# Graph attention with layer norm: x turned in 32 by 32 blocks on VectorE, layer-norm sums in the residual and on ScalarE

## The edit

x comes from DRAM as 32 by 32 blocks, placed so that VectorE's block transpose yields the whole transpose of a graph (with the features in another order, which the weights follow). VectorE turns the graphs of round g+2 during the projections of round g+1, ScalarE makes their high part right behind, and GpSimd their low part, with no PSUM bank in between. x is loaded a second time, into the buffer of the result, in place of GpSimd's copy. The residual's operation also sums its row, and ScalarE sums the squares of the deviations, in place of VectorE's statistics (the last two rounds keep those). The sum of the two kinds of edges and its high part stand after projection 5 in place of the end, and the Gram products wait for the projections in three steps in place of two. The bank xt_ps is renamed turn_s_ps.

```diff
+SQUARES_AFTER = ((), (0,), (1, 2), (3,))
+TURN_AFTER = {1: (0,), 2: (1,), 3: (2,), 4: (3,)}
+SUM_AFTER = 5
...
-        x_nodes = [sb(f"x_nodes{i}", [P, GB, D]) for i in range(2)]
+        x_blocks = sb("x_blocks", [P, GB, J, C, Q])
+        xt_whole = sb("xt_whole", [P, C, GB, N])
...
+            x_rows = x.rearrange("(i r b) (j k) d -> i r k (b j) d", r=2, b=GB, k=Q)
+            x_pairs = x.rearrange("(i r b) n d -> i r n b d", r=2, b=GB)
+            y_pairs = y.rearrange("(i r b) n d -> i r b n d", r=2, b=GB)
+            def load_blocks(rows):
+                for q in range(J):
+                    sp.dma_start(x_blocks[q * Q:(q + 1) * Q].rearrange("p b j c i -> p (b j) (c i)"),
+                                 rows[:, :, q * P:(q + 1) * P]).then_inc(blocks_loaded, 16)
+            load_blocks(x_rows[0, 0])
...
+            sp.wait_ge(x_turned, GB)
+            load_blocks(x_rows[0, 1])
+            sp.dma_start(y_nodes[0], x_pairs[0, 0]).then_inc(y_loaded[0], 16)
+            sp.wait_ge(wot_made, C)
+            sp.dma_start(y_nodes[1], x_pairs[0, 1]).then_inc(y_loaded[1], 16)
...
-            def transfers(g, parity, y_before=None, x_after=None):
+            def transfers(g, parity, y_before=None, x_again=None, x_after=None):
                 if x_after is not None:
+                    sp.wait_ge(x_turned, GB * (g + 2))
+                    load_blocks(x_after)
+                if x_again is not None:
                     for b in range(GB):
-                        sp.wait_ge(x_copied, GB * g + b + 1)
-                        sp.dma_start(x_nodes[parity][:, b], x_after[b]).then_inc(x_loaded[parity][b], 16)
+                        sp.wait_ge(y_stored[b], 16 * (g - 1))
+                    sp.dma_start(y_nodes[parity], x_again).then_inc(y_loaded[parity], 16)
                 if g is not LAST:
                     scale_to_rows(g)
                     coef_to_rows(g)
                 if y_before is not None:
...
-            def turn_x(g, parity, b):
-                pe.wait_ge(x_loaded[parity][b], x_loads(g, parity))
-                for c in range(C):
-                    last = nc.tensor.transpose(xt_ps[:, c], x_nodes[parity][:, b, c * P:(c + 1) * P], ident[:])
-                last.then_inc(xt_made, 1)
...
-                early, late = GRAM_ORDER[:-1], GRAM_ORDER[-1:]
+                early, middle, late = GRAM_ORDER[:-2], GRAM_ORDER[-2:-1], GRAM_ORDER[-1:]
+                pe.wait_ge(t_hi_made, NT * (g + 1) - 2)
+                pe.wait_ge(t_lo_made, NT * (g + 1) - 2)
+                gram(g, parity, 0, early)
+                gram(g, parity, 2, early)
                 pe.wait_ge(t_hi_made, NT * (g + 1) - 1)
                 pe.wait_ge(t_lo_made, NT * (g + 1) - 1)
-                gram(g, parity, 0, early)
-                gram(g, parity, 2, early)
+                gram(g, parity, 0, middle)
+                gram(g, parity, 2, middle)
...
-                if not last:
-                    pe.wait_ge(xt_lo_made, GB * (g + 1))
-                    turn_x(g + 1, 1 - parity, 0)
...
             def split_x(g, parity, b):
-                act.wait_ge(xt_made, GB * g + b + 1)
-                hi_of(xt_hi[parity][:, :, b], xt_ps[:]).then_inc(xt_hi_made, 1)
+                act.wait_ge(x_turned, GB * g + b + 1)
+                hi_of(xt_hi[parity][:, :, b], xt_whole[:, :, b]).then_inc(xt_hi_made, 1)
...
+            def sum_squares(g, parity, b):
+                act.wait_ge(mean_made, g + 1)
+                if b == 0 and g is not FIRST:
+                    act.wait_ge(var_made, g)
+                nc.scalar.activation(deviation[:, b], y_nodes[parity][:, b], ACT.Square, bias=ln_mean[:, b:b + 1],
+                                     accum_out=ln_square[:, b:b + 1]).then_inc(squares_made, 1)
...
-            def iteration(g, parity, first=False, last=False):
-                if not last:
-                    split_x(g + 1, 1 - parity, 0)
-                if not first:
-                    split_k(g - 1)
+            def iteration(g, parity, first=False, turns=True, last=False):
+                if first:
+                    for b in range(GB):
+                        split_x(1, 1, b)
                 copy_pl(g)
                 for b in range(GB):
-                    if not last and b:
-                        split_x(g + 1, 1 - parity, b)
                     if b == 1 and last:
                         exp_g(g)
                     if b == 2 and not last:
...
                     if b == GB - 1 and last:
                         split_k(g, last=True)
                     split_v(g, b)
+                    if not first and not last:
+                        for graph in SQUARES_AFTER[b]:
+                            sum_squares(g - 1, 1 - parity, graph)
                 if last:
                     for b in range(GB):
                         normalise(g - 1, 1 - parity, b)
                 else:
+                    act.wait_ge(v_made, GB * (g + 1))
                     for t in range(NT):
                         split_t(g + 1, t)
                         if t in NORMALISE_AFTER and not first:
                             for b in NORMALISE_AFTER[t]:
                                 normalise(g - 1, 1 - parity, b)
+                        if t in TURN_AFTER and turns:
+                            for b in TURN_AFTER[t]:
+                                split_x(g + 2, parity, b)
+                        if t == SUM_AFTER:
+                            split_k(g)
...
-            def split_x(g, parity, b):
-                dve.wait_ge(xt_hi_made, GB * g + b + 1)
-                lo_of(xt_lo[parity][:, :, b], xt_ps[:], xt_hi[parity][:, :, b]).then_inc(xt_lo_made, 1)
+            def turn_x(g, b, first=False):
+
+                dve.wait_ge(blocks_loaded, 16 * J * (g + 1))
+                if not first:
+                    dve.wait_ge(xt_hi_made, GB * (g - 1) + b + 1)
+                    dve.wait_ge(xt_lo_made, GB * (g - 1) + b + 1)
+                nc.vector.transpose(xt_whole[:, :, b].rearrange("p c (j k) -> p j c k", k=Q), x_blocks[:, b])\
+                    .then_inc(x_turned, 1)
...
             def residual(g, parity, b):
                 dve.wait_ge(o_made, GB * g + b + 1)
-                dve.wait_ge(x_copied, GB * g + b + 1)
-                nc.vector.tensor_tensor(y_nodes[parity][:, b], ring[b][:], y_nodes[parity][:, b], ALU.add)\
-                    .then_inc(resid_made, 1)
+                dve.wait_ge(y_loaded[parity], y_loads(g, parity))
+                nc.vector.scalar_tensor_tensor(out=y_nodes[parity][:, b], in0=ring[b][:], scalar=1.0,
+                                               in1=y_nodes[parity][:, b], op0=ALU.mult, op1=ALU.add,
+                                               accum_out=ln_sum[:, b:b + 1]).then_inc(resid_made, 1)
+            def mean(g):
+                dve.wait_ge(resid_made, GB * (g + 1))
+                if g is not FIRST:
+                    dve.wait_ge(ln_ready, g)
+                nc.vector.tensor_scalar(ln_mean[:], ln_sum[:], -1.0 / D, None, ALU.mult).then_inc(mean_made, 1)
...
+            def layernorm_seed(g):
+                dve.wait_ge(var_made, g + 1)
+                nc.vector.tensor_scalar(ln_var_half[:], ln_var[:], -0.5, None, ALU.mult)
+                nc.vector.tensor_scalar(ln_root[:, 0].bitcast(I32), ln_var[:].bitcast(I32), -0.5, ROOT_MAGIC,
+                                        ALU.mult, ALU.add).then_inc(ln_seed, 1)
             def layernorm_start(g):
-                dve.wait_ge(stats_made, GB * (g + 1))
-                step = 5 * g
+                dve.wait_ge(squares_made, GB * (g + 1))
+                nc.vector.tensor_scalar(ln_var[:], ln_square[:], 1.0 / D, LN_EPS, ALU.mult, ALU.add).then_inc(var_made, 1)
+                layernorm_seed(g)
...
-            def iteration(g, parity, first=False):
+                layernorm_seed(g)
+
+            def iteration(g, parity, first=False, turns=True):
                 before = None if first else (g - 1, 1 - parity)
-                split_x(g + 1, 1 - parity, 0)
+                if first:
+                    for b in range(GB):
+                        turn_x(1, b)
                 if before:
                     split_k(g - 1)
                 mask_diagonal(g, 0)
...
                 if before:
                     residual(*before, 2)
                 split_v(g, 0)
-                split_x(g + 1, 1 - parity, 1)
                 add_d(g)
                 if before:
                     residual(*before, 3)
                 mask_l(g)
                 split_v(g, 1)
+                if before:
+                    mean(g - 1)
                 edges_lt(g)
-                split_x(g + 1, 1 - parity, 2)
-                if before:
-                    bn(*before, 0)
-                    bn(*before, 1)
                 edges_g(g)
                 split_v(g, 2)
-                split_x(g + 1, 1 - parity, 3)
                 coefficients(g)
                 split_v(g, 3)
-                if before:
```

(144 more changed lines are left out.)

## What the kernel has to compute

```python
z_l = x @ W_lang.T;  z_g = x @ W_grav.T;  v = x @ W_V.T
zn  = z_l / max(norm(z_l), 1e-8)
A_l = max(zn @ zn.T, 0) * not_eye
d2  = max(sq + sq.T - 2 * z_g @ z_g.T, 0)            # sq = sum(z_g**2)
A_g = exp(-d2 / (2 * exp(log_sigma)**2)) * not_eye
K   = w * rows_to_one(A_l * adj) + (1 - w) * rows_to_one(A_g * adj)   # w = sigmoid(gate_logit)
y   = layernorm(x + (K @ v) @ W_O.T)
```

## Where the time went without the edit

| | before |
|---|---|
| time, median of three runs | 1197.97 us |
| the profiled execution: its own time | 1198.31 us |
| its span in the trace | 1195.9 us |
| PE (matmul) busy | 1178.8 us, 99% |
| DVE (VectorE) busy | 895.8 us, 75% |
| ACT (ScalarE) busy | 462.5 us, 39% |
| POOL (GpSimd) busy | 483.3 us, 40% |
| granted TensorE clock, mean | 0.996 |
| DMA: packets, bytes, share of the 16 engines' time | 57,326, 96.14 MB, 24.8% |
| share of PE in the chain that ended last | 97% |
| share of the transposes of x (PE xt_ps L301) in it | 5% |

### One profiled run, no edit

One profiled execution on the slowest core, in us unless ns is written; L12 is line 12 of the kernel. 1 busy time (PEld: TensorE's weight loads), 2 busy tenths in 40 slices (PEclk: granted clock), 3 DMA queues, 4 the chain that ended last, 5 costly groups with the idle time before them and its releaser, 6 DMA issues.

```text
span 1195.9 us, 20439 instructions
## 1 busy us (share of the span) xinstructions
PE 1178.8 (99%) x6329; PEld 1010.0 (84%) x6329; DVE 895.8 (75%) x1785; ACT 462.5 (39%) x770; POOL 483.3 (40%) x1016
## 2 busy tenths in 40 slices
PE   9999999999999999999999999999999999999995
PEld 8888888888888888888888888888888888888884
DVE  5567877777877777877777877777877777787777
ACT  4333334343334344334344234344334344334342
POOL 0134344444344444335444335434335434434432
PEclk9999999999999999999999999999999999999998
DMA  6111223221223221223231223221222231222111
GB/s 213 36 63 45 80 79 97 88 85 55 79 79 97 88 93 48 79 79 97 88 97 53 70 79 97 88 97 53 70 82 93 88 97 60 70 84 86 53 62 70
DMA packets 57326, 96.14 MB, mean 80 GB/s; under 512 B 14432, under 2 KB 14560, under 8 KB 57312
## 3 DMA queue, kind: packets, MB, share of 16 engines
q1 hardware_dynamic: 57312, 95.96, 24.8%
HBM read 62.19 MB, written 33.74 MB: 80 GB/s over the span
## 4 chain that ended last, share of the span: by engine, by line
PE 97%; DVE 2%; issue 1%; POOL 0%; ACT 0%; DVEq 0%; POOLq 0%
PE ring L294 44%; PE ring L320 10%; PE ring L322 10%; PE ring L321 9%; PE gram_ps L333 5%; PE gram_ps L334 5%; PE gram_ps L335 5%; PE xt_ps L301 5%; PE turn_ps L361 2%; PE ring L391 1%; PE gram_ps L294 0%; PE turn_ps L383 0%; DVE v_lo L645 0%; PE turn_ps L294 0%; DVE stats L842 0%
## 5 line engine op out<-in xcount | busy, mean ns | idle before, releaser
L645 DVE TENSOR_TENSOR t_lo<-ring,t_hi 128x512 fp32r<-128x512 f32 x256 | 173.3, 689 | 150.9 <-ACT t_hi L522 149.5
L294 PE MATMUL ring<-xt_hi,u_hi 128*128 128x512 f32 x640 | 249.4, 390 | 0.1
L294 PE MATMUL ring<-xt_hi,u_lo 128*128 128x512 f32 x640 | 249.1, 389 | 0.0
L294 PE MATMUL ring<-xt_lo,u_hi 128*128 128x512 f32 x640 | 249.0, 389 | 0.0
L522 ACT ACTIVATE t_hi<-ring 128x512 fp32r<-128x512 f32 x256 | 153.4, 599 | 183.5 <-PE ring L294 175.9
L320 PE MATMUL ring<-wvo_hi,xt_hi 128*128 128x512 f32 x512 | 211.5, 413 | 0.0
L522 ACT ACTIVATE v_hi<-ring 128x512 fp32r<-128x512 f32 x128 | 76.7, 599 | 326.2 <-PE ring L322 326.2
L322 PE MATMUL ring<-wvo_hi,xt_lo 128*128 128x512 f32 x512 | 200.6, 392 | 0.0
L321 PE MATMUL ring<-wvo_lo,xt_hi 128*128 128x512 f32 x512 | 199.4, 390 | 0.0
L333 PE MATMUL gram_ps<-t_hi,xt_hi 128*128 128x256 f32 x512 | 147.3, 288 | 0.1
L335 PE MATMUL gram_ps<-t_hi,xt_lo 128*128 128x256 f32 x512 | 144.7, 283 | 0.0
(11 more groups left out here) (142 smaller groups left out, 2076.2 us busy)
## 6 DMA issues: line engine op xcount, KB each, us to landing
x_nodes<-in_x SPq DMA_DIRECT2D x128, 256.0 KB, 2.8
out_y<-y_nodes SPq DMA_DIRECT2D x64, 256.0 KB, 2.0
out_y<-wo_raw SPq DMA_DIRECT2D x64, 256.0 KB, 2.0
wl_raw<-coef_dram SPq DMA_DIRECT2D x31, 512.0 KB, 3.5
wg_raw<-scale_dram SPq DMA_DIRECT2D x31, 256.0 KB, 3.7
wl_raw<-in_L_gnn_W_lang SPq DMA_DIRECT2D x4, 256.0 KB, 3.6
wg_raw<-in_L_gnn_W_grav SPq DMA_DIRECT2D x1, 1024.0 KB, 8.0
wo_raw<-in_L_gnn_W_O SPq DMA_DIRECT2D x1, 1024.0 KB, 10.1
```

What stands on the lines that cost most here:

```text
L294: last = nc.tensor.matmul(out, lhsT, rhs, start=(n == 0), stop=(n == len(pairs) - 1))
L645: return nc.vector.tensor_tensor(out, whole, hi.bitcast(F32), ALU.subtract)
```

## On the chip

Change in run time: +4.8%.

The changed kernel takes 1256.07 us (median of four runs, 1255.11 to 1258.79) against 1198.19 us before (median of four): 58 us more, a ratio of 1.0485 with a 95% interval of 1.0466 to 1.0505. The profiled execution is the slowest of the four, 1258.79 us; its span is 1257.0 us.

What follows compares the result with a forecast made beforehand. TensorE was taken to bound the kernel, a round about 35.7 us. Waits of 75 us against 56 us gained made it 19 us slower, less about 2 us in the setup: 1198 + 17 = 1215 us, range 1148 to 1243.

Steps and rivals of the forecast that it cites:

- the direction: Whole kernel: slower by the change, 1215 us against 1198; chance of slower 0.60.
- first gap: Before the Gram products begin: TensorE waits 1.0 us for the low half of t=5, which ends at 14.6 us.
- The gain: TensorE's chain: four transposes of each graph's x removed, 0.44 us a graph, 128 x 0.44 = 56 us.
- The 2 us forecast for the setup: Setup: about 2 us less, taken off the 19 us by which the kernel gets slower.
- The turn and the step: Projections 1 to 4: VectorE turns a graph in 0.68 us; each step to the next projection takes 2.42 us.
- The failed step: TensorE's waits before the Gram products: 2.5 us lost per round over some 30 rounds, 75 us.
- the second gap: Before the middle Gram chunk: edge sum, its copy and a normalise before t=6 and t=7 hold it about 0.9 us.
- The third gap: Before the last Gram chunk: the same work before t=6 and t=7 holds it about 0.6 us.
- The prediction's way to a faster kernel: Turn much shorter than 0.68 us or handoffs overlapping, so TensorE never waits: 1142 us; chance of faster 0.37.
- Its way to a slower one: Scale rows landing later behind more and smaller packets: worse than 1215 us; no size or separate chance given.

## Looking back

### Why the prediction was half right: the direction held, the size did not

**The main cause.** The change makes ScalarE wait, after each of projections 1 to 4, for VectorE to turn a graph, and VectorE turns it only after ScalarE's split of that same projection. Both engines work in order, so the splits (the high and low parts of each projection) advance by 2.49 us per projection where TensorE needs 1.70 us on average, and TensorE then waits for the last low parts of T before its Gram products: a first gap before the early Gram matmuls, a second before the middle ones, a third before the last. Together with the edge sum placed before the last two splits this costs 37.68 - 33.95 = 3.7 us in each round, more than the 1.8 us that the removed transposes give. The round took 35.72 us before. Shown by moving only these two things: with the copies of x one projection later the kernel took 1184.2 us, with the edge sum last 1199.1 us, and with both 1140.1 us, with no wait left before the Gram products, against 1256.1 us.

**The gain** of 56 us forecast from the removed transposes was right. With both moves made the kernel is 58 us faster than before: 56.2 us in the rounds, of 33.95 us in place of 35.72, and 1.3 in the setup. The 2 us forecast for the setup were 2.8 in the changed kernel.

**The turn and the step** were nearly right: 0.70 us for a turn against 0.68 forecast, 2.49 us for a step from one projection's split to the next (2.57 for the first) against 2.42. Over four steps that adds up to 0.37 us: projection 5 was split 13.67 us after the first projection matmul in place of 13.3. The Gram matmul then began 0.15 us after the low part's end (615.19 to 615.34 in the timeline), which the forecast put at nothing. So the first gap was 1.5 us in place of 1.0.

**The failed step** is the size of the loss per round, forecast at 2.5 us and measured at 3.7, and in it first of all the second gap, forecast at 0.9 us and measured at 1.5. The forecast doesn't say how it came by the 0.9 us; worked again from the rows of the kernel before, an edge sum of 0.68 us, its length there at the round's end, gives an estimate of 1.0, and the longer sum gives the rest. In its new place GpSimd is making the low parts of x, and the sum takes 1.22 us: it ends about 0.55 us after the GpSimd operation that runs when it begins, in each of 30 rounds. With GpSimd held back until the sum was made it took 0.68 us again, and the kernel 1236.3 us, 20 us less. The third gap, forecast at 0.6 us, was 0.4. The gaps add up to 3.4 us in the round looked at; after each, the next Gram matmul follows the first by 0.19 us in place of 0.12, which is another 0.2. The 1.2 us too few are about 37 us over 30 rounds, nearly all of the 41 us between the forecast 1215 and the measured 1256.

**A cost that was not forecast** is the clock. In the profiled execution, which took 2.7 us longer than the median, the granted clock stood at 1.2 in place of 2.4 GHz in three stretches of together 17 us; the view by windows (us of each window, busy times, granted clock, DMA share, GB/s), in the order of the three:

```profile
82.50:92.80 10.30, 8.66 (x39) 8.43 (x40) 4.89 (x6) 1.77 (x4) 1.97 (x2) 0.50 0.52 102
393.10:396.50 3.40, 3.40 (x19) 3.40 (x18) 0.69 (x1) 0.00 (x0) 0.00 (x0) 0.50 0.88 227
1072.40:1075.80 3.40, 3.40 (x19) 3.40 (x18) 0.69 (x1) 0.00 (x0) 0.00 (x0) 0.50 0.87 225
```

The three rounds that hold them took 40.4, 39.1 and 39.2 us against 37.7, so 5.7 us in all. TensorE had been idle before each or as it began: for 3.4 us up to 83.5 us of the span, for 1.5 us up to 391.2, for 1.6 us up to 1070.6. The Trainium skill, "TensorE: Matmul & The Clock Gate", Part 1, says that the reduced rate is the default state and that activity releases it. The kernel with both moves, which has no such gap, agrees: its clock was full from 5.8 to 1128.8 us of its span. But a gap of 1.5 us doesn't always bring the clock down: the other rounds of the changed kernel had such gaps too, and with the edge sum last the profiled execution had one of 2.5 us and 29 of 1.3 to 1.7 us at full clock. That the gaps are the cause was not tested by itself.

**The rivals.** The prediction's way to a faster kernel was that a turn would be much shorter than 0.68 us or that the engines' work would overlap, so that TensorE never waits. The turn was not shorter (0.70 us), and in the changed order ScalarE waited for 122 of the 128 turns; with both moves made TensorE did not wait before the Gram products, and the kernel took 1140.1 us, near the 1142 that the prediction gave for that case. Its way to a slower one, that the scale rows (the per-node factors that come by way of DRAM) would land later, did not come about: they landed 3.8 us after their issue, against 3.7 before, although the packets rose from 57,326 to 123,376, and the 1140.1 us were reached with all of them.

### What to carry to other kernels

When two engines work in order and hand one item back and forth, the length of the round trip per item, not the busy share of either (66% and 43% here), is what a third engine sees; ask of every new pair of operations whether the second needs to follow the first at once. One slot of distance between VectorE's turn and ScalarE's copy was worth 72 us of 1256. Work that the next stage doesn't need belongs behind the last item that it waits for. And a duration read in one place of a round need not hold in another, where other engines are at work: the edge sum took 0.68 us by itself and 1.2 beside GpSimd.

### What the runs showed of the hardware

The edge sum is a VectorE operation with two inputs from SBUF. It took 0.68 us with GpSimd at rest, and 1.17 to 1.71 us in the changed kernel while GpSimd ran its subtractions, up to 1.86 us with the copies later. Of the block transposes, with one SBUF input, 56 ran beside these subtractions and took 0.67 to 0.70 us; of the low parts of T, which read PSUM and SBUF, 62 did and took 0.68 to 0.69. The Trainium skill, "GPSIMD Engine Reference", section 1 (Specifications), says that GpSimd's SBUF interfaces are shared with VectorE, with contention for VectorE instructions with two SBUF inputs; the runs agree.

A fp32 block transpose of 128 by 512 costs VectorE about what its other operations of that size cost, 0.70 us against 0.68 to 0.69; 0.44 us is what the four transposes of a graph took in TensorE's chain.
